# Attention and expert block on Trainium2: the order of TensorE's work written as a table, one row of maxima instead of two

## The chip, the cores and the metric

The kernel runs on the 8 cores of one Trainium2 chip. Each core takes one sequence of the batch and runs the same program on it; nothing is exchanged between cores. The metric is the device time of the slowest core in microseconds (us). Engines by the names of the profile: PE is TensorE's products, PEld its weight loads, DVE is VectorE, ACT ScalarE, POOL GpSimd. SP only issues transfers; its queue is shown as SPq.

## The reference, cut

A sequence has 1024 tokens of 256 features. Three levels of windowed attention (windows of 128, 256 and 512 tokens that overlap by 64, 8 heads of 32) are followed by a layer of 8 routed experts and a shared one.

```python
def _mha(x, Win, bin_, Wout, bout):
    qkv = x @ Win.T + bin_                       # 8 heads of 32
    scores = jnp.einsum('bqhd,bkhd->bhqk', q, k) * scale
    attn = jax.nn.softmax(scores, axis=-1)
    out = jnp.einsum('bhqk,bkhd->bqhd', attn, v).reshape(B, T, D)
    return out @ Wout.T + bout
# per level: outs = [_mha(cur[:, i:i+chunk], ...) for i in range(0, L, chunk - 64)], cut to L, chunk *= 2
x = x + _L0_attn_ref(_layernorm(x), ...)         # three levels
x = x + _L0_ffn_ref(_layernorm(x), ...)          # router, top 2 of 8 experts, shared expert
```

## The kernel before

**Groups and bursts.** Attention is cut into twelve groups of heads, h = 0 to 11: level l, unit u (half of the windows) and half hg of the heads, h = 4l + 2u + hg. A group has four heads g = 0 to 3 and one, two or four bursts (levels 0, 1, 2) of up to 512 columns per head. Level l of unit u needs what the groups of the level before have left for its tokens.

**The steps of a group.** K and Q (line 1053, products of 320 to 512 columns in three passes, six instructions each) give keys and queries; ACT writes their upper halves (line 705), DVE the rests (line 819), into `pack`. After Q, SP issues twelve transfers (line 550) from `pack` to `stacked`, one of three slots (h % 3). SP (S9.0, S9.1 and so on in the table of the changed kernel, lines 1080 and 1083) are products of queries with keys, whose maximum over the keys DVE takes (line 827); groups 0 to 5 and 8 take them from `pack`, the others from `stacked`, and wait for its transfers. MT (line 1090) turns the sixteen columns of maxima into rows; DVE writes them negated as two rows, a rounded one and its rest (lines 834 and 837); SP issues two transfers (line 557) of these into rows 96 and 97 of `stacked`, opposite rows of ones. So the scores come out with the maximum already taken off: ST (line 1113), one instruction or a few per head, into one of two banks, `st`. The first ST of a group waits for the stack and for the rows (lines 1095 and 1096). ACT takes the exponential (line 727) of each head. PS and PV (line 1133) sum the exponentials and weigh the values V (line 1061). After a group's last burst, INV and NORM divide on DVE, and POOL writes the lower half `xt_lo` (line 647), for which K of the next level waits.

**What sets the order.** All engines, and SP's queue, walk one plan (`attention_plan`, line 106) in the same order; each does what of a step is its own. `cell(k, ...)` writes a burst: four ST with other steps between them, then the PS and PV that the burst before owes. SP's queue is in the plan's order too, so transfers of rows stand behind the transfers of the stacks that were planned ahead of them. The maxima of group h + 1 are laid over the cells of group h, in level 2 one SP behind each ST (line 163), and MT behind the last. PT, PB, PC prepare the next level's weights; OP is the last projection; F1, FN, T2, LG, LT, TP, LP, CW, CT route tokens to experts, CB, W1 and W2 are the experts; they are laid at hooks.

Of the kernel before, what the change touches and what calls it, by code (L numbers as in the profile page):

```python
# [105 lines left out]
def attention_plan(levels, out_tiles):  # L106

    cells = [(l, u, hg, b) for l in range(len(levels)) for u in range(2) for hg in range(2)  # L110
             for b in range(len(levels[l].bursts(u)))]
    K, Q, S, V, MT = {}, {}, {}, {}, {}
    for l in range(len(levels)):
        for u in range(2):
            V[l, u] = values_of(levels, l, u)
            for hg in range(2):
                h = 4 * l + 2 * u + hg
                K[h], Q[h], MT[h] = [("K", l, u, hg)], [("Q", l, u, hg)], [("MT", l, u, hg)]
                S[h] = maxima_of(levels, l, u, hg)
    fill = lambda *ops: [("FILL", op) for op in ops]  # L120
    prep = {l: fill(*[("PC", l, m, c) for m in range(2) for c in range(2)]) for l in (1, 2)}
    plan, owed = [], []

    def sums():
        plan.extend(owed)
        owed.clear()

    def cell(k, *between):
        l, u, hg, n = cells[k]
        for g in range(4):  # L130
            plan.append(("ST", l, u, hg, n, g))
            plan.extend(between[g] if g < len(between) else [])
            if k >= FIRST_OUT and g % 2:
                plan.append(("HOOK", ROOMS[g // 2]))
        sums()
        ends = n == len(levels[l].bursts(u)) - 1
        owed.extend([("PS", l, u, hg, n)] + ([("INV", l, u, hg)] if ends else []) + [("PV", l, u, hg, n)]
                    + ([("NORM", l, u, hg)] if ends else []))

    plan += [("T1", 0), ("T1", 1)] + K[0] + Q[0] + K[1] + S[0] + Q[1] + MT[0] + S[1] + fill(("PT", 1)) + V[0, 0]  # L140
    plan += MT[1] + fill(("PB", 1)) + prep[1][:2]
    cell(0, K[2], Q[2], prep[1][2:3], prep[1][3:])
    cell(1, S[2], K[3], Q[3], MT[2])
    cell(2, S[3], V[0, 1][:1], V[0, 1][1:], MT[3])
    cell(3, fill(("PT", 2)), [], K[4], Q[4])
    sums()
    plan += S[4][:4] + K[5] + V[1, 0] + S[4][4:] + Q[5] + MT[4] + fill(("PB", 2)) + prep[2][:2]
    cell(4, prep[2][2:3], S[5][:4], prep[2][3:], K[6])
    cell(5, Q[6], S[5][4:], [], MT[5])
    cell(6, K[7], [], Q[7], S[6][:2])  # L150
    cell(7, S[6][2:4], S[6][4:6], S[6][6:7], S[6][7:] + MT[6])
    cell(8, V[1, 1][:1], S[7][:2], V[1, 1][1:], S[7][2:4])
    cell(9, K[8], S[7][4:6], Q[8] + S[7][6:], MT[7])
    cell(10, K[9], S[8][:4], Q[9], V[2, 0][:1])
    cell(11, S[8][4:8], [], V[2, 0][1:], S[8][8:12])
    sums()
    plan += S[8][12:] + fill(("PR",)) + MT[8] + fill(("PW1",))
    more = {(8, 1): K[10], (8, 2): Q[10], (9, 0): fill(("PWO",)), (9, 1): K[11], (9, 2): Q[11], (9, 3): V[2, 1][:1],
            (10, 0): V[2, 1][1:]}
    for h in range(8, 12):  # L160
        for n in range(4):
            after = S[h + 1][4 * n:4 * n + 4] if h < 11 else []
            x = [after[g:g + 1] for g in range(4)]
            x[1] = x[1] + more.get((h, n), [])
            if (h, n) == (9, 1):
                x[3] = x[3] + fill(("PX",))
            if 4 * h + n - 20 == FIRST_OUT:
                x[0], x[2] = x[0] + [("OP", 0)], x[2] + [("OP", 2)]
            if h < 11 and n == 3:
                x[3] = x[3] + MT[h + 1]  # L170
            cell(4 * h + n - 20, *x)
    sums()
# [102 lines left out]
def block_kernel(nc, x, winT, wout0, wout1, woutT, bins, bouts, wrT, ebias,  # L275
# [76 lines left out]
    with ExitStack() as ctx:  # L352
# [41 lines left out]
        nm = sb("nm", [16, 3, 2, P])  # L394
# [209 lines left out]
        def _(pool):  # L604
# [21 lines left out]
            for s in range(3):  # L626
                gp.memset(stacked[96:98, s, 0, :, :].bitcast(F32), 1.0).then_inc(ones_in, 1)
# [153 lines left out]
        def _(dve):  # L781
# [18 lines left out]
            def attn_op(op):  # L800
# [29 lines left out]
                if kind == "MT" and not by_act(op):  # L830
                    h = number(*op[1:])

                    wait(dve, rows_in[slot(h)], 32 * earlier(h))
# [162 lines left out]
        def _(pe):  # L996
# [30 lines left out]
            def attn_op(op):  # L1027
# [63 lines left out]
                if kind == "ST":  # L1091
                    _, l, u, hg, b, g = op
                    lev, k, h = levels[l], st_no[op], number(l, u, hg)
                    if (b, g) == (0, 0):
                        pe.wait_ge(stack_in[slot(h)], STACK * (earlier(h) + 1))
                        pe.wait_ge(rows_in[slot(h)], 32 * (earlier(h) + 1))
# [190 lines left out]
```

## Time and profile before

| | |
|---|---|
| median of 3 runs | 400.62 us (399.41 to 409.23) |
| profiled execution, its own time | 400.99 us |
| its span on the slowest core (6) | 399.1 us (cores 392.3 to 399.1) |
| PE busy / PEld busy | 308.5 / 220.7 us |
| DVE / ACT / POOL busy | 199.3 / 123.8 / 52.4 us |
| chain that ended last | PE 53%, issue 23%, DVE 11%, POOL 4%, DMA 3%, SPq 3%, ACT 2% |

Busy times are summed over the instructions of an engine. "Idle before" in a row is the time that the engine stood still just before that instruction, and behind the arrow stands what the profile holds to have released it; "issue" means that it found nothing. The granted clock (PEclk) is a share of 2.4 GHz: 1.00 is 2.4 GHz throughout, 0.50 would be 1.2 GHz throughout.

### The profile page before, as it was taken

To read this page: it belongs to the slowest core of one execution; us is meant where nothing else is said; L and a number is where in the kernel's file an instruction comes from. 1 tells how busy PE (TensorE), PEld (TensorE's weight loads), DVE (VectorE), ACT (ScalarE), POOL (GpSimd) and SP (SyncE) were. 2 spreads that over 40 slices of the span, in tenths; PEclk is the share of its full clock that TensorE was granted. 3 is DMA by queue.
4 is the path that set the end of the run, shared out by engine and by line. 5 is a ranking of instruction groups with operands and counts; after the bars stand their busy time and mean duration, and the time that the engine had idled before them with its cause. 6 is when DMAs were issued, how large, how long until landed. Compare 5 with 4: busy or idle time off the path is not lost.

```text
span 399.1 us, 5481 instructions; the slowest of 8 cores (392.3 to 399.1 us)
## 1 busy us (share of the span) xinstructions
PE 308.5 (77%) x2024; PEld 220.7 (55%) x2024; DVE 199.3 (50%) x459; ACT 123.8 (31%) x236; POOL 52.4 (13%) x66
## 2 busy tenths in 40 slices
PE   7479843868967569636849959769779989999897
PEld 2377633757535456515626425336336658878685
DVE  2481351355325082423696628554664464948370
ACT  1322420211124233213405424332434702616060
POOL 2600010100000010100110003801050041130300
PEclk9787995886688687897877989998995999999999
DMA  6749484033653351060700436700000000000000
GB/s 161 234 107 203 100 180 95 3 78 81 140 140 85 76 127 34 0 141 20 158 4 0 90 71 225 152 11 1 3 1 2 0 2 26 2 27 2 0 27 28
DMA packets 22222, 28.31 MB, mean 71 GB/s; under 512 B 4349, under 2 KB 12211, under 8 KB 22195
## 3 DMA queue, kind: packets, MB, share of 16 engines
q1 hardware_dynamic: 22195, 27.94, 29.7%
q8 instruction: 17, 0.28, 0.3%
q14 instruction: 10, 0.08, 0.1%
HBM read 7.78 MB, written 1.05 MB: 22 GB/s over the span
## 4 chain that ended last, share of the span: by engine, by line
PE 53%; issue 23%; DVE 11%; POOL 4%; DMA 3%; SPq 3%; ACT 2%; POOLq 0%; DVEq 0%
PE gen L1023 18%; PE st L1113 7%; PE sum L1133 5%; DVE mx L827 5%; PE o L1133 4%; PE st L1240 3%; PE gen L1176 3%; PE gen L1083 3%; POOL cw L670 2%; DMA bouts_sb<-bout 2%; SPq L550 2%; PE st L1023 2%; PE gen L1170 2%; ACT pack L705 1%; PE gen L1240 1%
## 5 line engine op out<-in xcount | busy, mean ns | idle before, releaser
L727 ACT ACTIVATE probs<-st 128x512 f32<-128x512 f32 (+2 forms) x112 | 61.1, 575 | 120.1 <-PE st L1113 119.4
L827 DVE TENSOR_REDUCE mx<-gen 128x1 f32<-128x512 f32 (+3 forms) x110 | 68.7, 672 | 45.5 <-PE gen L1083 28.4
L1113 PE MATMUL st<-stacked 98*128 98x512 f32 (+3 forms) x184 | 54.8, 375 | 41.8 <-issue 38.1
L1113 PEld LDWEIGHTS st<-stacked 98*128 98x128 f32 x184 | 34.0, 218 | 66.5 <-issue 60.3
L647 POOL TENSOR_TENSOR xt_lo<-o_n,xt_hi 128x512 fp32r<-128x512 f32 (+2 forms) x12 | 14.1, 1178 | 228.2 <-DVE xt_hi L864 228.2
L819 DVE SCALAR_TENSOR_TENSOR pack<-gen,bcol,pack 128x512 fp32r<-128x512 f32 x16 | 12.0, 750 | 45.0 <-ACT pack L705 45.0
L1133 PE MATMUL sum<-probs,ones 128*32 128x512 f32 (+4 forms) x368 | 31.4, 452 | 0.8 <-DVE o_n L849 0.8
L1133 PE MATMUL o<-probs,v_sb 128*32 128x512 f32 (+4 forms) x368 | 29.7, 433 | 0.5 <-issue 0.5
L1023 PE MATMUL gen<-xt_hi,wl_hi 128*128 128x448 f32 (+3 forms) x46 | 20.7, 450 | 11.1 <-DVE xt_lo L809 4.7
L1083 PE MATMUL gen<-stacked 96*128 96x512 f32 (+1 forms) x80 | 27.1, 386 | 1.7 <-DVE mx L827 1.7
L1240 PE MATMUL st<-late 128*128 128x256 f32 x108 | 25.4, 385 | 1.1 <-ACT probs L727 1.1
L984 DVE SCALAR_TENSOR_TENSOR late<-late 128x256 f32<-128x256 f32 x36 | 15.1, 420 | 16.3 <-ACT late L775 16.1
L1240 PEld LDWEIGHTS st<-late 128*128 128x128 f32 x108 | 19.8, 190 | 5.2 <-ACT probs L727 1.5
L705 ACT ACTIVATE pack<-gen,bcol 128x512 fp32r<-128x512 f32 x16 | 11.0, 688 | 32.2 <-PE gen L1023 32.2
L670 POOL TENSOR_TENSOR cw<-sp,half 128x16 f32<-128x16 f32 x4 | 11.6, 2903 | 65.3 <-DVE sp L975 65.3
L1133 PEld LDWEIGHTS o<-probs,v_sb 128*32 128x32 f32 x368 | 11.9, 117 | 14.4 <-issue 10.5
L1023 PE MATMUL gen<-xt_lo,wl_hi 128*128 128x448 f32 (+3 forms) x46 | 19.7, 429 | 0.0
L764 ACT ACTIVATE late<-gen 128x512 f32<-128x512 f32 (+1 forms) x15 | 8.1, 537 | 37.1 <-PE gen L1224 37.0
L1023 PE MATMUL gen<-xt_hi,wl_lo 128*128 128x448 f32 (+3 forms) x46 | 19.4, 421 | 0.0
L1023 PE MATMUL gen<-x_hi,w_hi 128*128 128x256 f32 x56 | 18.8, 336 | 0.0
L1023 PEld LDWEIGHTS gen<-xt_hi,wl_hi 128*128 128x128 f32 x46 | 11.1, 240 | 13.0 <-DVE xt_lo L809 5.0
L1083 PEld LDWEIGHTS gen<-stacked 96*128 96x128 f32 x80 | 15.4, 213 | 3.7 <-DVE mx L827 1.9
(186 smaller groups left out, 551.7 us busy)
## 6 DMA issues: line engine op xcount, KB each, us to landing
stacked<-pack SPq DMA_DIRECT2D x144, 128.0 KB, 2.4
late<-winT SPq DMA_DIRECT2D x3, 768.0 KB, 8.0
late<-rw SPq DMA_DIRECT2D x2, 512.0 KB, 4.6
late<-x SPq DMA_DIRECT2D x1, 1024.0 KB, 5.4
late<-rw SPq DMA_DIRECT2D x1, 1024.0 KB, 7.6
out<-late SPq DMA_DIRECT2D x4, 256.0 KB, 2.1
late<-woutT SPq DMA_DIRECT2D x3, 256.0 KB, 7.0
probs<-x SPq DMA_DIRECT2D x1, 512.0 KB, 5.5
```

What stands on the lines that cost most here:

```text
L647: gp.tensor_tensor(xt_lo[:, xslot(l + 1), hg, u * BANK:u * BANK + cu], o_n[:, 0:cu], xt_hi[:, xslot(l + 1), hg, u * BANK:u * BANK + cu].bi ...
L670: gp.tensor_tensor(cw[:, 0, :, :], sp[:, 5, :, :], half[:, :, :], ALU.pow).then_inc(cw_c, 1)
L705: ac.activation(per_window(dst, l, u), windows(bk[:, :], l, u), ACT.Identity, bias=bias).then_inc(hi_done, 1)
L727: ac.activation(queries(probs[:, (k - 1) % 2, g * BANK:(g + 1) * BANK]), queries(st[:, g % 2 * BANK:(g % 2 + 1) * BANK]), ACT.Exp, scale=S ...
L819: ve.scalar_tensor_tensor(per_window(pk[:, lo, 0:n], l, u), windows(bk[:, :], l, u), bias, per_window(pk[:, hi, 0:n], l, u).bitcast(F32), ...
L827: ve.tensor_reduce(mx[:, slot(number(l, u, hg)), t0:t0 + n], bk[:, 0:n * lev.width].rearrange("p (t k) -> p t k", k=lev.width), AX_X, ALU. ...
L984: ve.scalar_tensor_tensor(tanh, tanh, 1.0, hs[:, e, :], ALU.add, ALU.mult).then_inc(t1_done, 1)
L1023: last = te.matmul(dst, a(k), c(k), start=(n == 0), stop=(n == 3 * KD - 1))
L1083: last = te.matmul(dst, stacked[0:96, slot(h), 1, g, j * P:(j + 1) * P], stacked[0:96, slot(h), 0, g, c0:c0 + lev.width], start=True, stop ...
L1113: last = te.matmul(st[:, c:c + qv], stacked[0:98, slot(h), 0, g, c0 + kt * P:c0 + (kt + 1) * P], stacked[0:98, slot(h), 1, g, c0:c0 + qv], ...
L1133: last = te.matmul(dst[32 * g:32 * g + 32, col:col + qv], v_sb[:, u, j, 32 * h:32 * h + 32] if kind == "PV" else ones[:, :], probs[:, (k - ...
L1240: te.matmul(bk[:, 0:D], hs[:, e, t * P:(t + 1) * P], w2_sb[:, e, :], start=(e == 0), stop=False)
```

## The change

The plan is read from a table, `ORDER`, in place of `cell` calls. In it ST is one head's scores, `=` the PS, INV, PV and NORM that a burst owes, S9.3 the fourth product for maxima of group 9, M9 is MT, R9 a new step ROW, K9 and Q9 keys and queries, V10.2 the values, C, A and B the preparation, H a hook. A new step W6 (WARM) issues six products of the identity with itself, 128x256, whose result nobody reads.

- The maxima are one row: DVE's second instruction and the second transfer are gone, and products of scores take 97 rows.
- The row's transfer is issued by ACT's queue, at ROW, and not by SP.
- In level 2 the sixteen products for maxima of the next group stand in the first three of four cells; MT stands ahead of the last cell.
- `=` stands freely, often a cell earlier than before.
- 29 identity products in eleven places, two of them ahead of the first keys.

```diff
+ORDER = """
+ST ST ST K4 = ST Q4 = S4.0 S4.1 S4.2 W4 K5 S4.3 V10.0 S4.4 S4.5 S4.6 S4.7 C2.0 M4 Q5 W3 V10.2 R4 W3 C2.1
...
+ST S9.11 S9.12 ST = S9.13 Q10 ST S9.14 S9.15 ST = M9
+ST R9 ST ST ST
...
+"""
-                if kind == "MT":
-                    h = number(*op[1:])
-                    sy.wait_ge(a_dve, a_dve_no[op])
-                    for r in range(2):
-                        sy.dma_start(stacked[96 + r:97 + r, slot(h), 1, :, :].bitcast(F32),
-                                     nm[:, slot(h), r, :]).then_inc(rows_in[slot(h)], 16)
+                if kind == "ROW":
+                    h = number(*op[1:])
+                    act.wait_ge(a_dve, a_dve_no[("MT", *op[1:])])
+                    ac.dma_start(stacked[96:97, slot(h), 1, :, :].bitcast(F32),
+                                 nm[:, slot(h), :]).then_inc(rows_in[slot(h)], 16)
-                    ve.tensor_scalar(nm[:, slot(h), 0, :].bitcast(F32R), bk[0:16, 0:P], -1.0, None, ALU.mult)\
-                        .then_inc(nmh_done, 1)
-                    dve.wait_ge(nmh_done, h + 1)
-                    ve.scalar_tensor_tensor(nm[:, slot(h), 1, :].bitcast(F32R), bk[0:16, 0:P], -1.0, nm[:, slot(h), 0, :],
-                                            ALU.mult, ALU.subtract).then_inc(a_dve, 1)
+                    ve.tensor_scalar(nm[:, slot(h), :].bitcast(F32R), bk[0:16, 0:P], -1.0, None, ALU.mult)\
+                        .then_inc(a_dve, 1)
-                        last = te.matmul(st[:, c:c + qv], stacked[0:98, slot(h), 0, g, c0 + kt * P:c0 + (kt + 1) * P],
-                                         stacked[0:98, slot(h), 1, g, c0:c0 + qv], start=True, stop=True)
+                        last = te.matmul(st[:, c:c + qv], stacked[0:97, slot(h), 0, g, c0 + kt * P:c0 + (kt + 1) * P],
+                                         stacked[0:97, slot(h), 1, g, c0:c0 + qv], start=True, stop=True)
+                if kind == "WARM":
+
+                    k = sum(o[0] == "ST" for o in attn[:attn.index(op)])
+                    wait(pe, exp_done, k - 1)
+                    dst = st[:, k % 2 * BANK:k % 2 * BANK + BANK // 2] if k else o_bank[:, 0:BANK // 2]
+                    for _ in range(op[2]):
+                        te.matmul(dst, ident[:, :], spread_tile(ident[:, :], BANK // 2 // P), start=True, stop=True)
```

Which way this moves instructions, at three places. First SP's queue from the last small load of level 0 to the loads of expert weights, before (`stacked<-pack` are stacks, twelve transfers each; `stacked<-nm` are rows):

```order
L572 DMA late<-sb 1x256
L557 DMA stacked<-nm 1x16x128 x2
L550 DMA stacked<-pack 32x2x512 x24
L557 DMA stacked<-nm 1x16x128 x4
L550 DMA stacked<-pack 32x2x512 x24
L557 DMA stacked<-nm 1x16x128 x2
L579 DMA late<-rw 128x8x128 x2
```

and of the change, where line 563 is what was line 550:

```order
L578 DMA late<-sb 1x256
L563 DMA stacked<-pack 32x2x512 x60
L585 DMA late<-rw 128x8x128 x2
L587 DMA late<-sw 128x2x128
L563 DMA stacked<-pack 32x2x512 x48
L590 DMA b_st<-late 18x256
```

The rows have left SP's queue; five stacks (groups 2 to 6) now follow each other. They stand in ACT's queue. From the end of group 7 to the exponentials of group 9 that was, before (line 727 is the exponential, 705 the halves of K and Q, 710 the values, 740 the rounding of expert weights):

```order
L710 ACTIVATE v_sb<-gen 128x512
L727 ACTIVATE probs<-st 128x2x192
L740 ACTIVATE w_hi<-late 128x2304
L727 ACTIVATE probs<-st 128x512 x6
L705 ACTIVATE pack<-gen,bcol 128x512
L727 ACTIVATE probs<-st 128x512 x4
L705 ACTIVATE pack<-gen,bcol 128x512
L727 ACTIVATE probs<-st 128x512 x8
```

and is in the change (lines 738, 711, 716 and 751 in the same parts, 721 the row):

```order
L716 ACTIVATE v_sb<-gen 128x512
L738 ACTIVATE probs<-st 128x2x192 x2
L751 ACTIVATE w_hi<-late 128x2304
L721 DMA stacked<-nm 1x16x128
L738 ACTIVATE probs<-st 128x512 x6
L711 ACTIVATE pack<-gen,bcol 128x512
L738 ACTIVATE probs<-st 128x512 x4
L711 ACTIVATE pack<-gen,bcol 128x512
L738 ACTIVATE probs<-st 128x512 x3
L721 DMA stacked<-nm 1x16x128
L738 ACTIVATE probs<-st 128x512 x6
```

The row of group 9 stands behind 13 of group 8's 16 exponentials, and three more of group 8 stand behind it.

Third, PE at the end of group 8, before (line 1113 scores, 1083 products for maxima, 1090 MT, 1133 PS and PV); the third row from the end is group 9's first scores, the one behind it group 10's first product for maxima:

```order
L1113 MATMUL st<-stacked 128x512
L1083 MATMUL gen<-stacked 128x512
L1090 MATMUL gen<-ident,mx 16x128
L1133 MATMUL sum<-probs,ones 32x512 x4
L1133 MATMUL o<-probs,v_sb 32x512 x4
L1113 MATMUL st<-stacked 128x512
L1083 MATMUL gen<-stacked 128x512
L1113 MATMUL st<-stacked 128x512
```

and of the change (line 1122 scores, 1092 products for maxima, 1099 MT, 1142 PS and PV):

```order
L1092 MATMUL gen<-stacked 128x512 x2
L1122 MATMUL st<-stacked 128x512
L1142 MATMUL sum<-probs,ones 32x512 x4
L1142 MATMUL o<-probs,v_sb 32x512 x4
L1099 MATMUL gen<-ident,mx 16x128
L1122 MATMUL st<-stacked 128x512 x5
L1142 MATMUL sum<-probs,ones 32x512 x4
L1142 MATMUL o<-probs,v_sb 32x512 x4
L1122 MATMUL st<-stacked 128x512
L1092 MATMUL gen<-stacked 128x512 x2
```

MT of group 9 moved from behind group 8's last scores to ahead of its last cell, whose four scores now stand bare, with the first of group 9 behind them.

## Rows read from the trace of the kernel before

**Rows 1.** Waits of PE: line waited for, us in total, times, longest.

```profile
PE st L1113 <- issue: 38.1, 8, 12.0
PE gen L1090 <- DVE mx L827: 8.8, 8, 2.2
```

**Rows 2.** PE's timeline: start, us, [idle before]; first scores of groups 2, 7 to 10.

```profile
66.07 0.82 PE L1113 MATMUL st<-stacked 98*128 98x128 f32 x3 [12.02 <-issue]
181.70 0.77 PE L1113 MATMUL st<-stacked 98*128 98x256 f32 x2 [6.93 <-issue]
210.12 0.76 PE L1113 MATMUL st<-stacked 98*128 98x512 f32 x1 [3.22 <-DMA stacked<-nm]
235.46 0.47 PE L1113 MATMUL st<-stacked 98*128 98x512 f32 x1 [4.95 <-issue]
261.12 0.48 PE L1113 MATMUL st<-stacked 98*128 98x512 f32 x1 [2.92 <-issue]
```

**Rows 3.** Timeline of SP's queue: start, us from first to last, transfers.

```profile
46.33 17.09 SPq L550 DMA_DIRECT2D stacked<-pack  x24
63.47 11.45 SPq L557 DMA_DIRECT2D stacked<-nm  x4
...
223.80 9.01 SPq L550 DMA_DIRECT2D stacked<-pack  x12
232.85 1.23 SPq L557 DMA_DIRECT2D stacked<-nm  x2
```

**Rows 4.** Line 557 (rows), then line 550 (stacks): duration in ns, landing.

```profile
L557 SPq DMA_DIRECT2D stacked<-nm x24: 503/590/598, 39.0 to 288.0; - x24
DMA to landing us min/median/max: 1.8/1.9/2.5
L550 SPq DMA_DIRECT2D stacked<-pack x144: 586/597/1995, 22.1 to 257.9; - x144
DMA to landing us min/median/max: 2.3/2.4/3.8
```

**Rows 5.** Chain of waits in order: last transfer of group 2's stack.

```profile
54.65 3.06 DMA stacked<-pack
```

**Rows 6.** PE's timeline: three products that wait for a division or DVE.

```profile
90.71 0.74 PE L1023 MATMUL gen<-xt_hi,wl_hi 128*128 128x448 f32 x1 [2.96 <-DVE mx L827]
164.32 0.76 PE L1023 MATMUL gen<-xt_hi,wl_hi 128*128 128x512 f32 x1 [3.19 <-issue]
270.11 0.55 PE L1023 MATMUL gen<-wo_hi,xt_hi 128*128 128x256 f32 x1 [2.93 <-issue]
```

**Rows 7.** Stretch: us, busy of PE, PEld, DVE, ACT, POOL, PEclk, DMA, GB/s.

```profile
42.00:324.00 282.00, 210.37 (x1486) 143.11 (x1489) 140.50 (x294) 92.24 (x174) 30.23 (x23) 0.84 0.31 71
```

**Rows 8.** Chain: K, Q of group 8, PS, PV, six full-precision products.

```profile
164.32 2.90 PE gen L1023 x6
168.38 1.43 PE gen L1023 x6
169.83 0.70 ACT pack L705
...
264.67 0.99 PE sum L1133 x8
265.66 0.86 PE o L1133 x8
...
325.39 2.79 PE st L1240 x12
```

**Rows 9.** Timeline, PE and ACT: group 11's first four scores, nothing between.

```profile
290.17 0.73 PE L1113 MATMUL st<-stacked 98*128 98x512 f32 x2
290.71 2.27 ACT L727 ACTIVATE probs<-st 128x512 f32<-128x512 f32 x4 [1.61 <-PE st L1113]
291.36 0.99 PE L1113 MATMUL st<-stacked 98*128 98x512 f32 x2 [0.45 <-ACT probs L727]
```

More of the change, by code:

```diff
@@ L103, in values_of @@
     return [("V", l, u, v) for v in range(0, len(levels[l].steps(u)), 2)]
-def attention_plan(levels, out_tiles):
[L110 to L172, printed above, removed]
@@ new lines @@
+ORDER = """
+T0 W2 T1 K0 Q0 S0.0 K1 S0.1 S0.2 S0.3 Q1 M0 R0 S1.0 S1.1 S1.2 S1.3 A1 M1 V00.0 V00.2 R1 C1.0 B1 C1.1 K2
+ST Q2 ST ST C1.2 C1.3 ST
+ST S2.0 S2.1 S2.2 S2.3 K3 Q3 ST W4 M2 ST R2 S3.0 S3.1 S3.2 S3.3 ST =
+ST ST ST V01.2 M3 W1 ST W1 A2 = R3 V01.0
+ST ST ST K4 = ST Q4 = S4.0 S4.1 S4.2 W4 K5 S4.3 V10.0 S4.4 S4.5 S4.6 S4.7 C2.0 M4 Q5 W3 V10.2 R4 W3 C2.1
+ST C2.2 ST S5.0 S5.1 S5.2 ST S5.3 C2.3 ST K6 S5.4 Q6
+ST B2 S5.5 S5.6 S5.7 ST M5 = ST R5 W3 ST =
+ST ST S6.0 V11.2 ST S6.1 K7 Q7 ST S6.2 S6.3
@@ new lines @@
+ST = ST S6.4 S6.5 ST S6.6 S6.7 M6 R6 ST =
+ST V11.0 S7.0 ST S7.1 ST S7.2 ST S7.3 = S7.4 S7.5
+ST S7.6 K8 ST S7.7 ST Q8 M7 ST R7 =
+ST K9 ST S8.0 S8.1 S8.2 S8.3 ST Q9 ST V20.0 S8.4 =
+ST S8.5 S8.6 S8.7 ST V20.2 ST ST S8.8 S8.9 S8.10 S8.11 = S8.12 S8.13 S8.14 S8.15 PR M8 P1 R8
+ST S9.0 S9.1 S9.2 ST S9.3 S9.4 ST ST S9.5 S9.6 S9.7 S9.8
+ST ST K10 ST S9.9 ST S9.10 =
+ST S9.11 S9.12 ST = S9.13 Q10 ST S9.14 S9.15 ST = M9
+ST R9 ST ST ST
+ST = ST S10.0 S10.1 ST S10.2 PO ST S10.3 S10.4
+ST ST S10.5 = S10.6 S10.7 ST S10.8 ST K11 S10.9 PX S10.10 = S10.11
@@ new lines @@
+ST ST S10.12 ST S10.13 Q11 S10.14 ST
+ST S10.15 W1 ST = M10 ST R10 V21.0 ST
+ST ST = S11.0 S11.1 S11.2 ST V21.2 S11.3 ST S11.4 S11.5 =
+ST S11.6 ST S11.7 O0 ST S11.8 ST H S11.9 S11.10 O2
+ST ST = S11.11 ST H S11.12 ST S11.13 H S11.14 S11.15
+ST ST H = M11 R11 H ST ST H =
+ST ST ST W6 H ST = H
+ST ST H ST W1 ST H
+ST ST H ST ST H =
+ST = H ST H ST ST =
+"""
+def attention_plan(levels, out_tiles):
+    bursts = [(l, u, hg, b) for l in range(len(levels)) for u in range(2) for hg in range(2)
+              for b in range(len(levels[l].bursts(u)))]
+    group = lambda h: (h // 4, h // 2 % 2, h % 2)
+    fills = {"PR": ("PR",), "P1": ("PW1",), "PO": ("PWO",), "PX": ("PX",)}
+    plan, owed, heads, warm = [], [], 0, 0
+    for word in ORDER.split():
+        kind, at = word[0], word[1:].split(".")
+        if word == "ST":
+            l, u, hg, n = bursts[heads // 4]
+            plan.append(("ST", l, u, hg, n, heads % 4))
+            heads += 1
+            if heads % 4 == 0:
+                ends = n == len(levels[l].bursts(u)) - 1
+                owed.append([("PS", l, u, hg, n)] + ([("INV", l, u, hg)] if ends else []) + [("PV", l, u, hg, n)]
+                            + ([("NORM", l, u, hg)] if ends else []))
+        elif word == "=":
+            plan += owed.pop(0)
+        elif word in fills:
+            plan.append(("FILL", fills[word]))
+        elif word == "H":
+            plan.append(("HOOK", 1.0))
+        elif kind == "T":
+            plan.append(("T1", int(at[0])))
+        elif kind in "KQ":
+            plan.append((kind, *group(int(at[0]))))
+        elif kind == "S":
+            plan.append(maxima_of(levels, *group(int(at[0])))[int(at[1])])
+        elif kind in "MR":
+            plan.append(({"M": "MT", "R": "ROW"}[kind], *group(int(at[0]))))
+        elif kind == "V":
+            plan.append(("V", int(at[0][0]), int(at[0][1]), int(at[1])))
+        elif kind == "C":
+            plan.append(("FILL", ("PC", int(at[0]), int(at[1]) // 2, int(at[1]) % 2)))
+        elif kind in "AB":
+            plan.append(("FILL", ({"A": "PT", "B": "PB"}[kind], int(at[0]))))
+        elif kind == "O":
+            plan.append(("OP", int(at[0])))
+        elif kind == "W":
+            plan.append(("WARM", warm, int(at[0])))
+            warm += 1
+        else:
+            raise ValueError(word)
+    assert heads == 4 * len(bursts) and not owed
@@ L393, in block_kernel @@
         mx = sb("mx", [P, 3, 16])
-        nm = sb("nm", [16, 3, 2, P])
+        nm = sb("nm", [16, 3, P])
         rinv = sb("rinv", [P, BANK])
@@ L626, in _ @@
             for s in range(3):
[L627 removed]
+                gp.memset(stacked[96:97, s, 0, :, :].bitcast(F32), 1.0).then_inc(ones_in, 1)
             pool.wait_ge(ones_in, 3)
@@ L831, in attn_op @@
                     h = number(*op[1:])
[L833 to L838 removed]
+                    wait(dve, rows_in[slot(h)], 16 * earlier(h))
+                    ve.tensor_scalar(nm[:, slot(h), :].bitcast(F32R), bk[0:16, 0:P], -1.0, None, ALU.mult)\
+                        .then_inc(a_dve, 1)
                 if kind == "INV":
@@ L1095, in attn_op @@
                         pe.wait_ge(stack_in[slot(h)], STACK * (earlier(h) + 1))
-                        pe.wait_ge(rows_in[slot(h)], 32 * (earlier(h) + 1))
+                        pe.wait_ge(rows_in[slot(h)], 16 * (earlier(h) + 1))
                         pe.wait_ge(ones_in, 1 + slot(h))
```

3 lines of the change are left out of this document (1 added, 2 removed).

## The prediction, made before the changed kernel was run

> **What bounds the kernel now.** No engine does: PE is busy for 308.5 of 399.1 us. Read first the list of PE's waits [rows 1]: eight waits in front of products of scores, 38.1 us together, whose releaser the profile does not find. The timeline of PE shows them, each at the first scores of a group; four of the eight and one with a releaser stand in [rows 2], the others are groups 0, 3, 4 and 5. Then SP's queue [rows 3]: it issues the stacks of groups 2 and 3 from 46.33 to 63.42 us, and only then, at 63.47, the two rows of group 2's maxima. A transfer of a row takes 0.59 us to issue and lands 1.9 us later [rows 4]: the second, issued from about 64.1, lands at 66.0, and group 2's scores begin at 66.07 [rows 2]. Its stack had landed at 54.65 + 3.06 = 57.7 [rows 5]. So PE waited 8.4 us for 8 KB that stood behind another group's stack. Group 9 is the same: its rows are issued from 232.85, behind group 10's stack of 9.01 us, the second lands at about 235.4, PE starts at 235.46 [rows 3, 2]. PE is bound there by the order of SP's queue, not by work.
>
> The rest of the bound is the clock. From 42 to 324 us PE is busy for 210.4 of 282 us at a granted clock of 0.84 [rows 7]. After a wait the six products of K of group 8 take 2.90 us, those of Q, four microseconds later, 1.43 [rows 8]: 1.2 and 2.4 GHz. Of 282 us, (1 - 0.84) x 2 = 32%, or 90 us, ran at 1.2 GHz; at PE's busy share of 0.75 that is 67 us of work, and at 2.4 GHz it would take half as long: up to 34 us.
>
> **The change, part by part.** The sum is made against the profiled execution, 400.99 us with a span of 399.1; the median lies 0.37 us lower.
>
> Rows on ACT's queue, one instead of two. All 38.1 us can go, less what is late next. (a) Group 0: MT of group 1 now stands ahead of the values and waits for DVE's four reductions, and the first product for maxima stands ahead of K of group 1; together I take 1.7 us. (b) Group 2: the stack. It starts about 1.2 us earlier, since the rows of group 1 (two times 0.6) no longer stand ahead of it, and lands near 56.5; PE, which ran out at 66.07 - 12.02 = 54.05 [rows 2], now has group 3's products for maxima (about 1 us) and four identity products ahead of it and comes at 57 or later. No wait. (c) Groups 7, 9 and 10: the row itself. From MT a row needs DVE's small instruction, up to one exponential ahead of it on ACT (2.27/4 = 0.57 us, [rows 9]), 0.6 to issue and 1.9 to land [rows 4], some 3.4 us; PE has 2 to 2.5 us of work between. 3.2 us stay for the three. Net 38.1 - 1.7 - 3.2 = 33.2 us. The price of an issue on ACT's queue stands nowhere in this trace: from below nothing, from above 1.995 us, the longest issue of SP [rows 4]; I take 0.6, most of SP's. At 1.995 three groups lose 1.4 us more each.
>
> Late divisions. K of group 5, K of group 8 and the first last projection wait 2.96, 3.19 and 2.93 us [rows 6], the latter two for POOL's half of a division just ahead. `=` now comes up to a cell earlier and K or OP a cell later; K of group 5 stands behind three products for maxima instead of four, so its bank is free. 9.1 us go.
>
> MT. PE waits eight times, 8.8 us, for the last reduction [rows 1]. In level 2 PS and PV, or a whole cell, now lie between; groups 5 and 6 keep theirs. 6.3 of 8.8 us go. The small waits for banks I leave.
>
> Clock. Fewer waits leave fewer stretches at 1.2 GHz, and the identity products fill some. Bounds: nothing and 34 us. I take 15: half of the eleven stretches that follow a removed wait, not the ones in level 1's long runs of small products.
>
> Identity products. 27 of 29 lie where PE may have work next; the first two lie in the wait for the first `xt_lo`. Six full-precision products of the same size take 2.79 us [rows 8], 0.465 each at 2.4 GHz: 12.6 us; at 1.2 GHz twice that. Those in waits cost nothing. I take 12.6.
>
> New waits. The products for maxima of groups 6, 7, 10 and 11 read the stack. From Q to there pass ACT's half (0.70 us, [rows 8]) and DVE's, about as much, twelve issues (17.09/2 = 8.5 to 9.01 us [rows 3], 7.7 where each takes its median 0.6 and the next follows) and a landing of 2.4 [rows 4]: 11.5 to 12.8 us. Counting PE's work between Q10 and S10.0 (some thirteen scores or maxima at 1.43/6 = 0.24, two pairs of PS and PV at 0.99 + 0.86 [rows 8], the row's wait) gives 8 to 9.5, and between Q11 and S11.0 10. So 3.2 and 1.6 us are waited; groups 6 and 7 come out at 12 to 13 and just fit. PS straight behind its burst waits for the last exponential, about 0.8 us, at groups 4, 5, 6 and 11: 3.2. A cell of bare scores takes 2.2 us where four products are 1.0 [rows 9]; PE idles 1.0 to 2.0 in group 8's. Sum 10.
>
> 33.2 + 9.1 + 6.3 + 15 - 12.6 - 10 = 41.0 us. 400.99 - 41.0 = 360.0, against the median 359.6.
>
> A rule weighed against this. The rows show a stack's twelve issues at 8.5 us against a landing of 2.4 [rows 3, 4], so the queue's order is what costs. The Trainium skill, "DMA: Bandwidth & Descriptors", section "Issuing engines are not separate DMA queues", says that transfers issued by different engines interleave on the same 16 DMA engines, and that a second issuer saves only the issuing time, usually small. By the rows that time is the large part here; read strictly, the rule gives the second rival below.
>
> **The rivals.** (1) The stack takes the rows' place. Every group's maxima or scores then wait for twelve issues that begin when Q is split; groups 6 and 7 wait 2 us each as well, 10 and 11 twice what I took, and PE falls back to 1.2 GHz after each, so that the 15 us stay: 360 + 4 + 5 + 15 = 384. For it speaks that stacks are 144 issues of 0.6 us; against it that SP stands idle between them in level 2, and that PE's waits would lie in four places, not nine.
>
> (2) The row lands no earlier from ACT's queue, because stacks fill the same DMA engines. Then 33.2 us stay, with some 10 of the clock: 360 + 33 + 10 = 403, and, since a row no longer counts as two, about 400: no change. Against it: rows landed within 2.5 us at most, right behind twelve or 24 stack transfers [rows 4].
>
> (3) Slower. ACT walks its queue in order: at ROW it waits for MT's result on DVE and then issues, while exponentials stand behind, PE's next scores wait for their banks, and PS for them. Each of 12 rows would have to cost PE more than 41/12 = 3.4 us beyond the sum to end at no gain, 4.1 us to be 8 us slower (409). The nearest row, an issue of at most 1.995 us, is half of that.
>
> (4) The identity products hold 2.4 GHz through. Then 30 of 34 us of the clock come back, and half of the new waits: 360 - 15 - 5 = 340.
>
> **How the numbers follow.** Forecast 359.6 us, between 347 and 374, chance 0.62; (1) 374 to 390, 0.13; (2) 0.06; (3) 0.03; (4) 336 to 347, 0.16. The range of 8 in 10 leaves out (2), (3), half of (1) and a part of (4): 341 to 381. A measurement of this kernel tells 2%, 8 us, from no change. Faster by over 2% (under 392.6): 0.91; within 2%: 0.06; slower: 0.03.
>
> **What would show it.** Right: no wait of over 1.5 us at first scores of groups 2, 3, 4 and 5; group 2's scores near 57 us and group 8's near 173, where they were at 66.07 and 210.12 [rows 2]; rows issued by ACT within 1 us of DVE's instruction, landing in 1.8 to 2.5 us; new waits at the first product for maxima of groups 10 and 11; a clock of about 0.90 from 42 us to the start of the tail, and the last 75 us unchanged. Wrong: rows that land late (2); waits for exponentials behind ROW (3); a clock still at 0.84 with waits gone, which would cost the 15 us; or waits for the stack in groups 6 and 7 (1).

## The result and the profile after

The changed kernel takes 359.85 us (median of 4 runs, 359.75 to 360.28) against 401.51 us of the kernel before beside it. The ratio is 0.897, 95% interval 0.891 to 0.903. Forecast were 359.6 us, between 341 and 381. The profiled execution took 359.75 us, with a span of 357.9 us. Some executions of any of these kernels are slower because the cores of a die show a lower clock (409.23 us is one of the kernel before), and the ratios, and the medians from here on, leave them out: 400.6 and 359.8 us for the two.

PE's waits from 42 to 290 us in the changed kernel: line, releaser, us in total, times, longest. Line 1122 is scores, 1099 MT, 1142 PS and PV, 1092 products for maxima, 1032 full-precision products.

```profile
PE sum L1142 <- ACT probs L738: 6.1, 10, 1.2
PE gen L1099 <- DVE mx L838: 4.2, 4, 1.7
PE st L1122 <- DMA stacked<-nm: 3.0, 2, 2.2
PE gen L1198 <- DVE mx L838: 2.7, 1, 2.7
PE st L1122 <- issue: 2.6, 3, 1.6
PE gen L1092 <- DMA stacked<-pack: 2.1, 2, 1.8
...
PE st L1122 <- ACT probs L738: 1.7, 5, 0.5
...
PE gen L1032 <- DVE mx L838: 0.5, 1, 0.5
PE gen L1032 <- issue: 0.4, 1, 0.4
```

The 38.1 us ahead of first scores [rows 1] are 2.6, with 3.0 us for the row itself at two groups. What is left is spread over many sorts of wait, no single one longer than 2.7 us. PE's timeline shows the first scores of groups 0, 2, 7, 8, 9 and 10 (start, us, idle before and its releaser):

```profile
41.28 1.08 PE L1122 MATMUL st<-stacked 97*128 97x128 f32 x4 [1.42 <-DVE pack L830]
59.35 0.86 PE L1122 MATMUL st<-stacked 97*128 97x128 f32 x6
145.57 0.48 PE L1122 MATMUL st<-stacked 97*128 97x256 f32 x2 [1.59 <-issue]
169.04 0.77 PE L1122 MATMUL st<-stacked 97*128 97x512 f32 x1 [2.20 <-DMA stacked<-nm]
191.58 0.47 PE L1122 MATMUL st<-stacked 97*128 97x512 f32 x1 [0.82 <-DMA stacked<-nm]
219.20 0.70 PE L1122 MATMUL st<-stacked 97*128 97x512 f32 x2 [0.84 <-issue]
```

Groups 2, 7, 9 and 10 waited 12.02, 6.93, 4.95 and 2.92 us [rows 2], and now none, 1.59, 0.82 and 0.84. Group 0 still waits 1.42 us, and group 8 2.20 where it waited 3.22. The first products for maxima of groups 10 and 11 now wait for their stacks (line 1092), and the second of them is the longer:

```profile
195.85 1.19 PE L1092 MATMUL gen<-stacked 96*128 96x512 f32 x2 [0.23 <-DMA stacked<-pack]
...
223.59 0.93 PE L1092 MATMUL gen<-stacked 96*128 96x512 f32 x3 [1.84 <-DMA stacked<-pack]
```

The two sorts of transfer (duration of the issue in ns, min/median/max; time to landing in us): first the row on ACT's queue, then the stacks on SP's.

```profile
L721 ACTq DMA_DIRECT2D stacked<-nm x12: 510/511/582, 25.8 to 242.9; - x12
...
DMA to landing us min/median/max: 1.8/2.5/3.7
```

```profile
L563 SPq DMA_DIRECT2D stacked<-pack x144: 585/586/1941, 20.6 to 221.1; - x144
...
DMA to landing us min/median/max: 2.4/2.5/4.4
```

The stretch from 42 us to the tail, that of the whole kernel and then that of the identity products (line 1153) alone, with the columns of [rows 7] in the first:

```profile
42.00:282.80 240.80, 210.89 (x1533) 141.51 (x1536) 137.41 (x280) 92.86 (x173) 29.22 (x22) 0.90 0.36 81
```

```profile
42.00:282.80 240.80, 14.19 (x54) 9.90 (x54) 0.90 0.36 81
```

The tail behind it takes 75.1 us in both kernels (399.1 - 324.0 and 357.9 - 282.8), so the whole difference of the spans, 41.2 us, lies in this stretch, 282.0 against 240.8 us. It divides in three, by the two profiled executions. PE's idle time fell from 71.6 (282.0 - 210.37) to 29.9 us (240.8 - 210.89): 41.7. Its work without the identity products fell from 210.4 to 196.7 us (210.89 - 14.19) although it is the same work, at a granted clock of 0.90 for 0.84: 13.7. The identity products took 14.2. 41.7 + 13.7 - 14.2 = 41.2.

### The profile page after: what moved, and what is told of

The parts are those of the page before. It is cut to its first block, busy times and chain, and to the rows that moved or that the text cites. A ratio compares the mean times of both kernels' runs of the same rounds, so it can differ in the third digit from the quotient of the medians.

```text
span 357.9 us, 5574 instructions; the slowest of 8 cores (348.8 to 357.9 us)
## 1 busy us (share of the span) xinstructions
PE 311.9 (87%) x2082; PEld 222.5 (62%) x2082; DVE 197.2 (55%) x447; ACT 125.2 (35%) x236; POOL 52.4 (15%) x66
## 4 chain that ended last, share of the span: by engine, by line
PE 62%; issue 12%; DVE 10%; POOL 4%; ACT 4%; DMA 3%; SPq 3%; ACTq 0%; POOLq 0%; DVEq 0%
PE gen L1032 17%; PE st L1122 7%; PE sum L1142 6%; PE o L1142 5%; DVE mx L838 5%; PE gen L1092 4%; PE gen L1192 4%; SPq L563 3%; PE gen L1256 3%; PE st L1153 3%; PE st L1032 3%; POOL cw L676 2%; ACT probs L738 2%; DMA probs<-x 2%; PE st L1256 2%
## 5 line engine op out<-in xcount | busy, mean ns | idle before, releaser
L1122 PE MATMUL st<-stacked 97*128 97x512 f32 (+3 forms) x184 | 53.1, 374 | 8.9 <-DMA stacked<-nm 3.0
L1122 PEld LDWEIGHTS st<-stacked 97*128 97x128 f32 x184 | 32.4, 211 | 25.8 <-issue 18.5
L1142 PE MATMUL o<-probs,v_sb 128*32 128x512 f32 (+4 forms) x368 | 30.9, 447 | 0.0
L1092 PE MATMUL gen<-stacked 96*128 96x512 f32 (+1 forms) x80 | 25.8, 404 | 2.1 <-DMA stacked<-pack 2.1
L1256 PE MATMUL gen<-late 128*128 128x256 f32 x108 | 24.9, 382 | 0.0
L1256 PEld LDWEIGHTS gen<-late 128*128 128x128 f32 x108 | 20.0, 190 | 3.5 <-issue 0.8
L1032 PE MATMUL gen<-xt_hi,wl_hi 128*128 128x448 f32 (+3 forms) x44 | 18.1, 412 | 2.3 <-DVE xt_lo L820 1.4
L858 DVE STREAM_TRANSPOSE o_n<-sum 128x512 uint32<-128x512 uint32 (+2 forms) x12 | 8.0, 669 | 19.9 <-PE sum L1142 19.7
L1142 PEld LDWEIGHTS sum<-probs,ones 128*32 128x32 f32 x368 | 9.1, 114 | 15.7 <-ACT probs L738 10.3
L1032 PE MATMUL gen<-xt_lo,wl_hi 128*128 128x448 f32 (+3 forms) x44 | 16.9, 383 | 0.0
```

What stands on the lines that cost most here:

```text
L1032: last = te.matmul(dst, a(k), c(k), start=(n == 0), stop=(n == 3 * KD - 1))
L1092: last = te.matmul(dst, stacked[0:96, slot(h), 1, g, j * P:(j + 1) * P], stacked[0:96, slot(h), 0, g, c0:c0 + lev.width], start=True, stop ...
L1122: last = te.matmul(st[:, c:c + qv], stacked[0:97, slot(h), 0, g, c0 + kt * P:c0 + (kt + 1) * P], stacked[0:97, slot(h), 1, g, c0:c0 + qv], ...
L1142: last = te.matmul(dst[32 * g:32 * g + 32, col:col + qv], v_sb[:, u, j, 32 * h:32 * h + 32] if kind == "PV" else ones[:, :], probs[:, (k - ...
L1256: te.matmul(bk[:, 0:D], hs[:, e, t * P:(t + 1) * P], w2_sb[:, e, :], start=(e == 0), stop=False)
```

## The experiments

All times are medians; each ratio is to the kernel before, run beside it. The kernels ran on several chips, on which the kernel before took 399.0 to 400.6 us, so a difference of a microsecond or two between two kernels is to be read with their ratios and intervals. "Idle" and "work" are PE's idle and busy time from 42 us to 75.1 us ahead of the end of the profiled execution; where a kernel has identity products (changed, e3, e5, e6, e7, e12), they count as work.

| kernel | us | ratio, interval | idle | work | PEclk |
|---|---|---|---|---|---|
| before | 400.6 | | 71.6 | 210.4 | 0.84 |
| changed | 359.8 | 0.897, 0.891 to 0.903 | 29.9 | 210.9 | 0.90 |
| e1 order of before, one row, SP | 397.0 | 0.994, 0.991 to 0.998 | 64.3 | 214.6 | 0.82 |
| e2 order of before, one row, ACT | 366.2 | 0.917, 0.912 to 0.922 | 46.4 | 200.4 | 0.88 |
| e3 new order, one row, SP | 397.1 | 0.994, 0.991 to 0.997 | 59.6 | 219.4 | 0.85 |
| e4 changed, no identity products | 359.3 | 0.899, 0.895 to 0.903 | 37.7 | 202.5 | 0.89 |
| e5 as e3, row ahead of stack | 380.0 | 0.951, 0.948 to 0.954 | 48.5 | 212.0 | 0.88 |
| e6 changed, two rows, ACT | 366.1 | 0.915, 0.909 to 0.920 | 37.3 | 211.8 | 0.90 |
| e7 identity products doubled | 362.5 | 0.906, 0.901 to 0.911 | 27.9 | 215.6 | 0.93 |
| e8 old order to group 7, then new | 367.0 | 0.918, 0.916 to 0.921 | 49.1 | 198.7 | 0.88 |
| e9 new order to group 7, then old | 361.0 | 0.905, 0.902 to 0.908 | 39.0 | 202.2 | 0.89 |
| e10 as e4, nine sums later | 366.9 | 0.920, 0.916 to 0.923 | 44.0 | 203.8 | 0.88 |
| e11 as e4, five sums later | 358.3 | 0.894, 0.892 to 0.897 | 38.0 | 203.1 | 0.88 |
| e12 as e11, with identity products | 356.3 | 0.889, 0.887 to 0.892 | 31.1 | 204.5 | 0.92 |

### Row, queue, order (e1, e2, e3)

e1: the kernel before with one row.

```diff
-                    for r in range(2):
-                        sy.dma_start(stacked[96 + r:97 + r, slot(h), 1, :, :].bitcast(F32),
-                                     nm[:, slot(h), r, :]).then_inc(rows_in[slot(h)], 16)
+                    sy.dma_start(stacked[96:97, slot(h), 1, :, :].bitcast(F32),
+                                 nm[:, slot(h), :]).then_inc(rows_in[slot(h)], 16)
```

> The kernel before, its own order of work, with one thing of the change: one row of maxima for a group instead of two, still issued by SP where it was. Main theory (what held the first scores up was the row's place in SP's queue behind the copies of the next group): only the second row's issue of 0.6 us and the second DVE operation on the maxima (about 0.4 us) go at eight groups, so 393 to 398 us, and the idle time ahead of first scores stays at 30 us or more. Rival (the second row's own latency and write were what was waited for): 380 us or less.

Measured 397.0 us against 399.2 beside it: 2 us less, by the interval of the ratio 1 to 4. The main theory's number. PE's waits (line 1109 scores, 1086 MT, 1019 full-precision products):

```profile
PE st L1109 <- issue: 30.1, 8, 9.7
PE gen L1086 <- DVE mx L826: 9.0, 8, 2.2
PE gen L1019 <- issue: 7.3, 3, 3.2
...
PE gen L1019 <- DVE mx L826: 4.3, 2, 3.0
...
PE st L1109 <- DMA stacked<-nm: 2.2, 1, 2.2
```

32.3 us of waits stay ahead of first scores, of the 41.3 of the kernel before (38.1 and group 8's 3.22).

e2: the same with the row on ACT's queue, right behind MT.

```diff
+                if kind == "ROW":
+                    h = number(*op[1:])
+                    act.wait_ge(a_dve, a_dve_no[("MT", *op[1:])])
+                    ac.dma_start(stacked[96:97, slot(h), 1, :, :].bitcast(F32),
+                                 nm[:, slot(h), :]).then_inc(rows_in[slot(h)], 16)
```

> The kernel before, its own order of work, with one row of maxima, issued by ACT right behind the group's maxima. Main theory (rows, order and clock each carry a share; of the 38.1 us of waits ahead of first scores 33 go by ACT's queue): 366 to 372 us; the 9.1 us of late divisions and the 6.3 us of waits for maxima stay. Rival 1 (a row must be issued early AND its maxima formed early, which only the order laid anew does; ACT's queue alone gives little): 390 us or more. Rival 2 (the queue is all, the order adds nothing): 360 to 363 us.

Measured 366.2 us: 31 us by the queue alone, with the order of before. It is the main theory's number, at the edge of its range. Its waits of PE (line 1108 scores, 1085 MT, 1018 full-precision products, 1078 products for maxima):

```profile
PE gen L1085 <- DVE mx L825: 9.6, 8, 2.2
PE gen L1018 <- issue: 6.4, 3, 3.2
PE gen L1018 <- DVE mx L825: 4.4, 3, 3.0
PE gen L1078 <- DMA stacked<-pack: 4.2, 3, 2.1
PE st L1108 <- issue: 4.1, 4, 2.2
PE st L1108 <- DMA stacked<-pack: 3.1, 2, 1.9
...
PE st L1108 <- DMA stacked<-nm: 2.2, 1, 2.2
```

First scores wait 9.4 us (4.1 + 3.1 + 2.2) and not 32.3, and 4.2 us of waits for stacks are new. The waits for reductions and divisions stand as before (9.6 at MT; 6.4 and 4.4 at line 1018); these are what the new order takes away.

e3: the changed kernel with the row on SP's queue at the place of ROW (the lines of e2 with `sy`, in SP's part).

> The changed kernel with one thing undone: the row of maxima is issued by SP, at the same place of the order, instead of ACT. Main theory: SP's copies of stacks ahead of it hold the row up again at groups 2, 7, 9 and 10 (about 5, 7, 3 and 3 us), and the clock falls with the idle time: 376 to 384 us. Rival 1 (the order alone puts the maxima early enough that the queue does not matter): 360 to 363 us. Rival 2 (moving the row is everything): 393 us or more.

Measured 397.1 us: rival 2's number, and a miss for the main theory. On SP's queue the new order, with its identity products, gives nothing over e1 (397.0). Its waits and, at group 7, SP's queue and PE (line 563 stacks, 569 the row, 1100 MT, 1123 scores, 1143 PS and PV):

```profile
PE st L1123 <- issue: 32.0, 6, 8.4
PE st L1123 <- DMA stacked<-nm: 7.7, 2, 5.4
PE sum L1143 <- ACT probs L739: 5.6, 10, 0.9
...
PE gen L1100 <- DVE mx L839: 3.5, 3, 1.7
```

```profile
165.45 7.52 SPq L563 DMA_DIRECT2D stacked<-pack  x12
173.01 0.58 SPq L569 DMA_DIRECT2D stacked<-nm  x1
```

```profile
164.08 0.27 PE L1100 MATMUL gen<-ident,mx 128*16 128x128 f32 x1 [0.17 <-DVE mx L839]
...
175.05 0.76 PE L1123 MATMUL st<-stacked 97*128 97x256 f32 x2 [8.41 <-issue]
```

Group 7's MT is over at 164.35. Group 8's twelve copies start at 165.45 and hold the row back to 173.01. The order brings maxima forward, but the next group's Q as well; the row meets the stack in the queue either way. Against e1, PE's waits at MT and at full-precision products fall from 20.6 us (9.0 + 7.3 + 4.3) to 4.0 (3.5 + 0.5); those ahead of first scores rise from 32.3 to 39.7, and those for exponentials from 0.5 to 7.1 (5.6 + 1.5). So most of what the order saves is waited for again, about half of it at the row. The rest of the account isn't separated: e3 has the identity products, 15.4 us of them in the stretch, and e1 has none, and no run has the new order on SP's queue without them.

### The row's place in SP's queue (e5)

SP issues the row first, and the next group's stack behind it; `stack_of` holds the two waits and the twelve copies that stood under Q.

```diff
                 if kind == "Q":
                     h = number(*op[1:])
+                    r = attn.index(("ROW", (h - 1) // 4, (h - 1) // 2 % 2, (h - 1) % 2)) if h else 0
+                    if h == 0 or r < attn.index(op):
+                        stack_of(op)
...
                 if kind == "ROW":
...
+                    nxt = ("Q", (h + 1) // 4, (h + 1) // 2 % 2, (h + 1) % 2)
+                    if h < 11 and attn.index(nxt) < attn.index(op):
+                        stack_of(nxt)
```

> The changed kernel with the row of maxima issued by SP again, but the twelve copies of the next group's stack issued by SP behind the row instead of ahead of it. Main theory (what costs is the row's place behind twelve copies of 0.585 us, 7 us, in one queue, not which engine issues it): the waits for rows go, and stacks land up to 7 us later, ahead of the maxima of the next group; 364 to 376 us. Rival (it is the engine: a row issued by SP is late wherever it stands): 390 us or more.

Measured 380.0 us, between the two. The rival falls: rows issued by SP are in time, and the kernel is 17 us faster than e3. The main theory's size falls too, by 4 us and more, since the wait went over to the stacks (line 1101 is products for maxima; 576 is the stack, 563 the row; the view ends after nine of the twelve copies):

```profile
PE gen L1101 <- DMA stacked<-pack: 24.3, 5, 7.4
```

```profile
174.17 0.56 SPq L563 DMA_DIRECT2D stacked<-nm  x1
174.84 5.63 SPq L576 DMA_DIRECT2D stacked<-pack  x9
```

```profile
184.28 1.62 PE L1101 MATMUL gen<-stacked 96*128 96x512 f32 x3 [7.45 <-DMA stacked<-pack]
```

Row and stack are wanted within a few microseconds of each other, and on one queue one of them is late by the issues of the other. A second queue, here ACT's, removes most of both waits: 359.8 us against 380.0. The Trainium skill ("DMA: Bandwidth & Descriptors", "Issuing engines are not separate DMA queues") says that a second issuer saves only the time to start a transfer, usually small beside the transfer. For one transfer of this kernel that is so: 0.59 us to issue and 2.4 to 2.5 to land. Twelve in one queue take 7.5 us, three times a landing, and what another issuer saved was 31 us (e1 to e2).

### One row or two on ACT's queue (e6)

```diff
+                    for r in range(2):
+                        ac.dma_start(stacked[96 + r:97 + r, slot(h), 1, :, :].bitcast(F32),
+                                     nm[:, slot(h), r, :]).then_inc(rows_in[slot(h)], 16)
```

> The changed kernel with two rows of maxima again (the rounded one and the rest), both issued by ACT at the place of the one. Main theory (a second issue of 0.5 us on ACT ahead of exponentials and a second DVE operation of 0.4 us, at eight groups whose first scores wait or are near it): 361 to 365 us. Rival (ACT and DVE have room, nothing is late): 359 to 360.5 us.

Measured 366.1 us, 6.3 more than the changed kernel (7 by the ratios) and a microsecond above the range. On SP's queue the second row cost 2 us (e1), with an interval of 1 to 4; here it costs about three times that. Its transfers and waits (line 722 rows, 1126 scores, 1146 PS):

```profile
L722 ACTq DMA_DIRECT2D stacked<-nm x24: 510/590/1487, 27.9 to 253.9; - x24
...
DMA to landing us min/median/max: 1.8/2.6/5.9
```

```profile
PE st L1126 <- issue: 8.3, 5, 2.7
PE sum L1146 <- ACT probs L739: 7.0, 9, 2.3
...
PE st L1126 <- DMA stacked<-nm: 4.2, 2, 3.1
...
PE st L1126 <- ACT probs L739: 3.3, 7, 1.1
```

First scores wait 12.5 us (8.3 + 4.2) where the changed kernel has 5.6, and waits for exponentials, 10.3 (7.0 + 3.3), are up by 2.5: together 9.4. Two issues in succession take 1.14 us or more for a group and one 0.51, and DVE's second instruction is there again. With the row late at seven groups (5 + 2 waits), each part of its path counts; that this is all of the 6.3 us isn't shown.

### Which half of the order (e8, e9)

Both without identity products and with the row on ACT's queue. e8 is the order of before up to the last scores of group 7, then the table; e9 the reverse.

```diff
-ST R9 ST ST ST
-ST = ST S10.0 S10.1 ST S10.2 PO ST S10.3 S10.4
+ST S9.14 ST S9.15 M9 R9 = ST S10.0 ST S10.1 PO ST S10.2 ST S10.3 =
```

(the edit of e9, at one place)

> One row issued by ACT, no identity products; the order of before up to the last scores of group 7, and the changed order behind that. The two whole orders give 366.2 (before's, one row by ACT) and 359.3 us (the new one). Main theory (by the time at which group 8's scores start, 176.1 against 169.2 us, most of the 7 us lies in the first eight groups, by late divisions and waits for maxima there): 363 to 366 us. Rival (it is the maxima over three cells of groups 9 to 11): 359 to 361 us.

> One row issued by ACT, no identity products; the changed order up to the last scores of group 7, and the order of before behind that. Main theory (most of the order's 7 us lies in the first eight groups): 359 to 362.5 us. Rival (it is the maxima over three cells of groups 9 to 11): 364 to 367 us.

Measured 367.0 and 361.0 us. e8 is a microsecond above the forecast, e9 in it. The order of the first eight groups alone gives e2 to e9, 366.2 to 361.0. That of the last four (maxima over three cells of four, and sums in other places) gives nothing over the old front (366.2 and 367.0). Over the new one it gives 1.7 us (361.0 and 359.3), 2.3 by the ratios 0.905 and 0.899, whose intervals just overlap.

### The identity products (e4, e7)

```diff
-ST ST ST V01.2 M3 W1 ST W1 A2 = R3 V01.0
+ST ST ST V01.2 M3 ST A2 = R3 V01.0
```

and so at all eleven places (e4); every number doubled (e7).

> The changed kernel with one thing undone: no identity products (27 of 0.47 us, 12.6 us of PE's time). Main theory (most of them lie in waits that come back when they go, and they hold the clock a little): 355 to 361 us, no difference that counts. Rival 1 (they are pure cost on a chain that PE bounds): 347 to 351 us. Rival 2 (they hold the clock at its higher level, 2.4 GHz, over long stretches): 364 us or more, with a mean granted clock under 0.88 from 42 us to the tail.

> The changed kernel with every number of identity products doubled, 54 instead of 27. Main theory (the first 27 lay in waits and so cost nothing; the next 27, 12.6 us, mostly do not fit there): 365 to 370 us. Rival 1 (they buy clock for what they cost): 358 to 362 us. Rival 2 (each is pure cost, and the first ones were paid back by something else): 372 us or more.

Measured 359.3 and 362.5 us. Without them nothing is lost. In the profiled executions, with stretches that both end at the tail, 14.2 us of products go, idle time rises by 7.8 (29.9 to 37.7) and the other work by 5.8 (196.7 to 202.5), the granted clock falling from 0.90 to 0.89: some half of them lay in waits, and the rest is about what the other work loses at the lower clock. The clock isn't only that of one core: over the whole span, all eight cores and all executions counted here, it is 0.904 without them, 0.923 with them and 0.944 with twice as many. Doubled, they take 25.7 us of the stretch, 11.5 more, and cost 2.7 us; that is between the main theory and rival 1, and the intervals of the two kernels (0.901 to 0.911, 0.891 to 0.903) overlap a little.

### The sums put later (e10, e11, e12)

The remaining large wait was PS behind its own burst's exponential, 6.1 us at ten places. e10 puts nine such `=` behind the next ST; e11 only the five inside a group, not the four that stand ahead of the next group's first scores; e12 is e11 with the identity products.

```diff
-ST V11.0 S7.0 ST S7.1 ST S7.2 ST S7.3 = S7.4 S7.5
-ST S7.6 K8 ST S7.7 ST Q8 M7 ST R7 =
+ST V11.0 S7.0 ST S7.1 ST S7.2 ST S7.3 S7.4 S7.5
+ST = S7.6 K8 ST S7.7 ST Q8 M7 ST R7 =
```

> The changed kernel without identity products, and with nine bursts' sums of weights (those that stand right behind their own burst's last scores) put one product of scores later, so that the exponential that they wait for is over. Theory (6.4 us of waits of sums for exponentials, ten times): 354 to 357.5 us. Rival (the wait moves to the next scores or to the exponential, since ACT's chain sets the pace there): 358.5 to 360.5 us.

> The changed kernel without identity products, with five bursts' sums one product of scores later: only such as lie inside a group; those that stand ahead of the next group's first scores stay. Theory (the 7.6 us that the run with all nine moved lost came from the four at groups' ends, which had covered the landing of the next row): 357 to 360.5 us, as without the move or 1 to 2 us less. Rival (sums right behind their own scores cover something inside groups too): 362 us or more.

> The same five sums moved, with the 27 identity products of the changed kernel in their places. Theory (products lie in waits and neither cost nor gain): within 1.5 us of the run without them. Rival (they gain by the clock): 2 us or more under it.

e10 measured 366.9 us, 7.6 slower than e4 and outside both theories. Its waits for exponentials fell (line 1127), and those ahead of first scores (line 1107) rose from 8.3 us in e4 (5.2 and 3.1) to 14.9:

```profile
PE st L1107 <- issue: 7.7, 4, 3.7
PE st L1107 <- DMA stacked<-nm: 7.2, 3, 4.1
...
PE sum L1127 <- ACT probs L723: 2.5, 5, 0.9
```

The sums at a group's end had been PE's work while the next row was on its way. Where they move behind the first scores, PE waits bare for the row: group 5's wait is 4.11 us and was 0.66, group 6's 2.43 and was none, group 7's 3.66 and was 1.95. e11 leaves those four and measured 358.3 us, as expected: the loss is theirs. The five inner ones give nothing that can be told (e4: 0.899, e11: 0.894, intervals overlap). e12 measured 356.3 us, 2.0 less than e11 on the same chip, just the rival's number: ratios 0.889 and 0.894, with intervals that touch. In the two profiled executions it looks as if the products evened out the cores: e12's lie within 348.8 to 352.7 us, e11's within 348.2 to 358.2. Over the five executions of each that are counted here that isn't so: the mean of the cores falls from 353.0 to 351.1 us, nearly as much as that of the slowest, 356.7 to 354.4, at a clock of 0.930 for 0.904. In the order of e4 the same products raise the clock from 0.904 to 0.923 and the mean of the cores stays, 353.5 and 353.1. Why they would gain in one order and not in the other isn't shown. e12 is the fastest of all kernels here, 0.9% under the changed one by ratio, and their intervals (0.887 to 0.892, 0.891 to 0.903) touch.

## Why the prediction was right, and where it was not

The time, 359.85 against 359.6 us, and the sum against the span's difference, 41.0 against 41.2 us, agree more closely than their terms:

| term | forecast | from the profile after |
|---|---|---|
| rows on ACT's queue | 33.2 | 34.3: 41.3 before (38.1 and group 8's 3.2) less 2.6, 3.0 and 1.4 |
| late divisions | 9.1 | 9.8: all three waits gone, of the line's 10.7 (6.4 and 4.3) 0.9 left |
| MT | 6.3 | 4.6 (8.8 to 4.2) |
| clock | 15 | 13.7 |
| identity products | -12.6 | -14.2 |
| new waits | -10 | -9.4: 6.1 + 1.7 for exponentials, 2.1 for stacks, less 0.5 that was there |

The right column adds up to 38.8; the rest of the 41.2 lies in smaller waits that no term has. So that the two sums agree to 0.2 us is luck, and that of the new waits is luck inside its parts, as said below. The mechanism that the prediction names, and most of the terms, are what the runs show. The step that does not hold is the price of the identity products.

**What bounds the kernel.** Right: the row's place behind another group's stack. Taking only that away (e1 to e2) gives 31 of the 41 us. In the profiled executions first scores wait 22.9 us less and the work, by the clock, takes 14.2 less (214.6 to 200.4), while other waits, those for stacks above all, grow by 5.

**Rows.** The step's arithmetic held: three groups wait 3.25 us together (1.59 + 0.82 + 0.84), against 3.2; group 8 keeps 2.20. Its inputs did not all hold. An issue on ACT took 0.51, not 0.6 us, and a row lands in up to 3.7 us, where 1.8 to 2.5 was stated. Group 2's scores start at 59.35, not 57, and group 8's at 169.04, not 173. ACT did not issue every row within 1 us of DVE's instruction: those of groups 1, 4 and 5 stood 3.9, 2.6 and 3.4 us behind other work in ACT's queue, which none of their scores waited for by more than 0.2 us.

**Late divisions and MT.** The order takes them away, and MT by less than stated. With all 10 us of new waits put down to it, the prediction gives the order 5.4 us (9.1 + 6.3 - 10). With the row on ACT's queue it is worth 6.4 us with the products (e2 to the changed kernel, 366.2 to 359.8) and 6.9 without (e4). What the prediction doesn't see is that this hangs on the row: with the row on SP's queue the same order, products included, gives nothing (e3 against e1). Some 5 of the 6.9 us lie in the first eight groups. The order of the last four, with the maxima over three of four cells, gives between nothing and some 2 us.

**Clock.** 15 forecast, 13.7 found, at the 0.90 that was named. Most of it needs no identity products: e4 has 0.89, and e2, with neither order nor products, 0.88 where e1 has 0.82. The products add some: over all cores 0.904 to 0.923. Mostly a kernel with less idle time has the higher clock, but not step by step: the kernel before has 71.6 us of it and 0.84, e1 64.3 and 0.82.

**Identity products.** Their time in the sum was nearly right, 12.6 against 14.2 us, but as a price it fails. Taken at its word the sum gives 347 us for the kernel without them (359.6 - 12.6), and that kernel (e4) took 359.3. The prediction says that those in waits cost nothing, and then puts the time of all 27 on the path. The runs show that they cost nothing together: without them 7.8 us of waits and 5.8 us of slower work come back, which the terms for waits and clock had counted as gains of something else.

**New waits.** The sum of 10 was right and its parts were not: the stack takes 2.1 us and not 4.8 (0.23 at the first product for group 10's maxima, where 3.2 was stated; 1.84 at group 11's, for 1.6), and the waits of PS for exponentials are 6.1 us at ten places and not 3.2 at four. Group 9's products for maxima read the stack too, which the prediction leaves out; they did not wait. Group 8's cell of bare scores waits 0.46 us, not 1.0 to 2.0.

**The rivals.** (1), the stack in the rows' place, did not happen on two queues; e5 shows what it is on one: 24.3 us of waits for stacks and 380 us, near the 384 that was worked out, though by other parts: that was 9 us more of waits and 15 of the clock, and e5's clock is 0.88. (2), a row that lands no earlier from ACT's queue, falls with e2. (3), ACT held up at ROW, did not happen with one row: the 7.8 us of waits for exponentials are the new order's, as e3, whose rows SP issues, has 7.1. With two rows (e6) it begins, 2.5 us more. (4), 2.4 GHz held through by the products, falls with the granted clock of 0.90; even with twice as many it is 0.93.

## What to carry to other kernels

A small transfer that is wanted at once should not stand in the queue of a burst of others: look at the issuing time of what is ahead of it (twelve issues of 0.6 us) before its own latency, and give it another queue rather than another place, as on one queue much of the wait only changes its owner. Take the late thing away first: the new order was worth 6 to 7 us once the row came in time, and together with its products nothing before that. And work right ahead of a late transfer's consumer is cover: nine sums moved to save 6 us of waits cost 7.6, by the four that had been such cover.

## What the runs showed of the hardware that was not expected

Issued from ACT's queue, the 8 KB row takes 0.51 us to issue, where SP's queue took 0.59 before. In the new order it lands at a median of 2.5 us from ACT's queue and of 2.0 from SP's (e3); in the order of before at 2.1 (e2) and 2.0 (e1). Why isn't shown. At the same time the stacks, on SP's queue, land in 2.5 us and up to 4.4, where it was 2.4 and 3.8 before.

The longest landings of a row don't go with the queue. With two rows for a group on ACT's queue it is 5.9 us (e6), and with one row on SP's 5.8 (e3). Both rows were issued beside the large loads of expert weights: e6's at 110.4 us, the loads from 109.9; e3's at 127.8, the loads from 125.6. In the changed kernel, where the row of that group was issued at 108.4 and the loads at 109.4, the longest landing is 3.7 us, at another group.
